# Where VectorE multiplies the gates of a finished tile by their norm, in an 8-core attention and feed-forward kernel

**Profile.** The page is one execution under the profiler, slowest core; times in us unless marked ns, Lnnn a source line. Parts: engine busy times, 40 slices in busy tenths (PEclk is TensorE's granted clock), DMA queues, the critical chain, the costliest instruction groups (busy, mean ns, idle before and its releaser), DMA issues.

```text
span 3045.4 us, 30916 instructions; the slowest of 8 cores (3024.2 to 3045.4 us)
## 1 busy us (share of the span) xinstructions
PE 2249.5 (74%) x8778; PEld 919.0 (30%) x8778; DVE 2052.4 (67%) x2985; ACT 1695.4 (56%) x1774; POOL 539.8 (18%) x666
## 2 busy tenths in 40 slices
PE   5846677676786767767677540049999999999998
PEld 0212233232232223333333210014434344443433
DVE  0238768776777777776876727787767767676763
ACT  0158887887877878778787604623232333323231
POOL 0014452432422415223253000000000000000000
PEclk8868789887887888888888765569999999999999
DMA  9600102002011020110100147403333333333232
GB/s 255 225 32 0 36 0 75 10 4 81 1 39 46 0 76 9 28 57 0 56 1 18 38 129 255 162 9 75 71 82 66 91 66 89 68 75 81 63 84 52
DMA packets 212054, 198.31 MB, mean 65 GB/s; under 512 B 171880, under 2 KB 172025, under 8 KB 207790
## 3 DMA queue, kind: packets, MB, share of 16 engines
q1 hardware_dynamic: 208942, 185.98, 22.6%
q0 software_dynamic: 2944, 10.36, 1.4%
HBM read 125.33 MB, written 33.57 MB: 52 GB/s over the span
## 4 chain that ended last, share of the span: by engine, by line
PE 53%; DVE 13%; ACT 11%; DMA 7%; DVEq 6%; issue 5%; ACTq 3%; SPq 2%; POOL 1%; POOLq 0%
PE psH L1404 15%; PE psO L1421 15%; PE psZg L901 5%; DVE So L634 4%; PE psQ L932 4%; DMA xmid<-xr 3%; PE psZv L882 3%; PE psH L1407 3%; ACT sq L798 2%; PE psR L283 2%; DMA wst<-w1T 2%; PE psZg L893 1%; ACT hbf L725 1%; DVEq L626 1%; DVEq L604 1%
## 5 line engine op out<-in xcount | busy, mean ns | idle before, releaser
L1404 PE MATMUL psH<-w1q,q1f 128*128 128x512 bf16 x2048 | 489.7, 382 | 1.1 <-ACT iar L1360 1.1
L1421 PE MATMUL psO<-w2q,q2f 128*128 128x512 bf16 x2048 | 454.4, 380 | 9.5 <-DMA q2f<-q2h 9.5
L1367 ACT ACTIVATE h_act<-psH,cB 128x1024 bf16<-128x1024 f32 x128 | 142.6, 1114 | 478.3 <-PE psH L1407 471.4
L489 POOL TENSOR_SCALAR dg<-identb,wcv_sb 128x128 f32<-128x128 bf16 x256 | 319.2, 1261 | 40.9 <-DVEq L417 24.5
L932 PE MATMUL psQ<-sq,gs_sb 128*32 128x512 bf16 x512 | 187.2, 532 | 172.6 <-ACT sq L798 172.6
L634 DVE TENSOR_TENSOR_SCAN So<-mask,psm 128x2063 bf16<-128x2063 bf16 x64 | 285.3, 4458 | 9.0
L1421 PEld LDWEIGHTS psO<-w2q,q2f 128*128 128x128 bf16 x2048 | 195.7, 98 | 247.3 <-issue 19.2
L901 PE MATMUL psZg<-zg,dg 128*128 128x512 f32 x512 | 258.3, 650 | 13.7 <-POOLq L482 13.7
L478 POOL COPY zv<-halo 128x3 f32<-128x3 f32 x64 | 95.8, 1497 | 961.2 <-ACT zg L752 961.2
L1404 PEld LDWEIGHTS psH<-w1q,q1f 128*128 128x128 bf16 x2048 | 182.4, 98 | 243.2 <-issue 56.4
L764 ACT ACTIVATE tb<-phi 128x2048 f32<-128x2048 f32 x64 | 121.9, 1905 | 144.1 <-DVE phi L592 144.1
(11 more groups left out here) (188 smaller groups left out, 3496.5 us busy)
## 6 DMA issues: line engine op xcount, KB each, us to landing
wmh<-wmod SPq DMA_DIRECT2D x16, 1536.0 KB, 24.3
x_sb<-x SPq DMA_DIRECT2D x32, 512.0 KB, 6.0
xr<-x SPq DMA_DIRECT2D x64, 256.0 KB, 3.2
xmid<-xr SPq DMA_DIRECT2D x64, 256.0 KB, 3.4
wst<-w1T SPq DMA_DIRECT2D x16, 1024.0 KB, 5.4
wst<-w2T SPq DMA_DIRECT2D x16, 1024.0 KB, 6.1
x_sb<-xmid SPq DMA_DIRECT2D x32, 512.0 KB, 3.8
out<-x_sb SPq DMA_DIRECT2D x32, 512.0 KB, 3.0
```

What stands on the lines that cost most here:

```text
L489: i = e.tensor_scalar(out=dg_sb[G % 2][:, d * 128:(d + 1) * 128], in0=ident[:], scalar1=wcv_sb[:, (8 + oc) * 4 + d: (8 + oc) * 4 + d + 1], ...
L1367: e.activation(out=h_act[:, p * D:(p + 1) * D], in_=psY[:, (p % 2) * D:(p % 2) * D + D], func=AF.Gelu, scale=col(cB[u % 4], 13))
L1404: e.matmul(ph, q1f[:, fc * 128:(fc + 1) * 128], w1q[:, fc * FF + n0:fc * FF + n0 + 512], start=(fc == 0), stop=False)
L1421: i = e.matmul(ph, q2f[:, fc * 128:(fc + 1) * 128], w2q[:, fc * D + nn * 512:fc * D + (nn + 1) * 512], start=(fc == 0), stop=(fc == 31))
```

**Timings so far.**

| | before |
|---|---|
| time, median of 3 runs | 3051.11 us |
| profiled execution, its time | 3047.03 us |
| its span on the slowest core | 3045.4 us |
| spans of the eight cores | 3024.2 to 3045.4 us |
| busy TensorE / VectorE / ScalarE / GpSimd | 74% / 67% / 56% / 18% |
| phase A, roughly | slices 4 to 24 of 40 in the page |

**Computes.**

```python
h = layernorm(x) * (1 + ca) + sa                      # ca, sa, ga, ... : rows made from c
z = causal_conv4(h @ in_proj_w)                       # 2048 + 32 columns
x_val, x_gate, s_raw = z[:, :1024], silu(z[:, 1024:2048]), z[:, 2048:]
p_w = exp(clip(score_scale * s_raw)) * time_weight    # per position and head (32 heads)
re = cumsum(p_w * poly(x_val) * cos(x_val * theta)) / den     # theta: 4 values a channel
im = cumsum(p_w * poly(x_val) * sin(x_val * theta)) / den     # den = cumsum(p_w)
rs = rsqrt(mean over a head of re**2 + im**2)         # the norm
y  = (re * rs * ns_re) @ W_re + (im * rs * ns_im) @ W_im
x  = x + ga * ((y * x_gate) @ out_proj_w)
h  = layernorm(x) * (1 + cb) + sb
x  = x + gb * quantized_ffn(h)                        # 1024 -> 4096 (gelu) -> 1024
```

**Patch.** Of the four gate products of step 1 (and of step 2) on VectorE, the first two move from ahead of the scan of group g to behind it, and the other two from behind the scan to the end of the step, behind `av_poly` and `av_yg`. No instruction is added or taken out, and no other engine's list is touched.

```diff
                     if 0 <= g + 2 < NG:
                         av_conv(e, g + 2)
-                    if tail and oc in (1, 2):
-                        av_u(e, t - 1, 4 * (oc - 1))
-                        av_u(e, t - 1, 4 * (oc - 1) + 1)
                     if oc == 6 and t + 1 < NT:
                         av_den(e, t + 1)
                     if 0 <= g < NG:
                         av_scan(e, g)
                     if tail and oc in (1, 2):
-                        av_u(e, t - 1, 4 * (oc - 1) + 2)
-                        av_u(e, t - 1, 4 * (oc - 1) + 3)
+                        av_u(e, t - 1, 4 * (oc - 1))
+                        av_u(e, t - 1, 4 * (oc - 1) + 1)
...
                         av_yg(e, g - 1)
                     if tail and oc == 0:
                         av_sarg(e, t - 1)
+                    if tail and oc in (1, 2):
+                        av_u(e, t - 1, 4 * (oc - 1) + 2)
+                        av_u(e, t - 1, 4 * (oc - 1) + 3)
```

**Estimate beforehand.** No engine was taken as full: ScalarE and VectorE pass groups back and forth, VectorE idling for the norm. Seven tiles at 10.3 us give 72 us, so 3051 - 72 = 2979 us, range 2955 to 3010.

**Outcome.** Change in run time: -1.8%.

The changed kernel took 2998.1 us, median of 4 runs (2991.25 to 3000.42), against 3051.3 us of the kernel before, median of 4 runs: a ratio of 0.9822, 95% interval 0.9805 to 0.9839, so some 53 us faster. The forecast was 2979 us, 2955 to 3010.

The account below looks back on a forecast made before the run.

Parts of the forecast that it names:

- the sign: Whole kernel: the change makes it faster, chance 0.94, with 0.03 within 0.2% and 0.03 slower.
- the cause: VectorE, steps 1 and 2: the scan, inputs ready, stands behind products waiting for the norm; going first fills that wait.
- the norm: On TensorE, what VectorE stands idle for: 9.83 us in step 1, 5.57 us in step 2, 124.3 us in all.
- The sum: Whole kernel: seven tiles with a scan beside their tail, 7 x 10.3 = 72 us, so 3051 - 72 = 2979 us.
- The bound of 14 us for steps 1 and 2: VectorE, per tile: 19.5 us over two ordinary steps, less 5.5 us for the eight products that stay, at most 14 us.
- the cut to 10.3: Steps 1 and 2: ScalarE, without a gap, sets the pace with its Ln and Exp; 10 to 12 us, say 10.3.
- the term of 10.3 us a tile: Gain from steps 1 and 2 in each of seven tiles with a scan beside their tail, 72 us in all.
- The other side: TensorE's in-order queue holds the next step's products; filled wait returns at step end: 4 us a tile, 3083 us; slower 0.03.
- The eighth tile: Last tile's tail: it has no scan beside it and gains nothing.

**Why the prediction was right in the sign and the cause, and 19 us too hopeful.**

**The cause was right.** The forecast was that the scan stood behind gate products that it does not need, and that letting it go first fills VectorE's wait with work. The main cause of the 53 us is just that: with all four products put directly behind the scan the kernel took 2997.85 us, the whole gain, and with only the last two products moved to the end of the step 3051.69 us, none of it. VectorE's wait for psX, the banks into which TensorE spreads the norm, fell from 124.3 to 18.4 us. That VectorE could not step around the waiting product is what its timeline before shows: 9.83 us idle up to 825.09, though the scan's sine and cosine had been done at 802.29. The Trainium skill's page Perfetto Trace Analysis, section "Tensor Engine Instruction (MATMUL, LD_WEIGHTS)", says that VectorE, ScalarE and GpSimd are strictly first in, first out, and that TensorE's reordering is limited: it can pull weight loads ahead. The trace agrees: the scan did not pass the waiting product, and on TensorE no projection passed the waiting squares (6.55 us).

**What it waited for was named loosely.** The forecast called it the norm. The norm itself was not late: before, ScalarE began its Exp at 815.89 and took 0.63 us, and TensorE came to spread it only at 823.86, after the squares of the group that was scanned last, for which it had waited 5.06 us, and three more items of its list (timelines of ScalarE and of TensorE before):

```profile
815.89 0.63 ACT L816 ACTIVATE sr_sb<-sr_sb 32x512 f32<-32x512 f32 x1
```

```profile
814.14 3.23 PE L932 MATMUL psQ<-sq,gs_sb 128*32 128x512 bf16 x8 [5.06 <-ACT sq L798]
...
823.86 1.98 PE L949 MATMUL psX<-sr_sb,sel_sb 32*128 32x512 f32 x4
```

It is a place in a queue, behind the squares, as the projection later had one. The sum was not hurt by it.

**The bound of 14 us for steps 1 and 2 was about right, the cut to 10.3 was not.** The bound said what VectorE could gain, and the forecast took 10.3 of it because ScalarE, with its Ln and Exp, was to set the pace. The scans of steps 1 to 3 came 12.8 us earlier a tile: ScalarE did run almost without a gap (the longest in steps 1 and 2 of the tile shown was 1.63 us), but VectorE's waits for it in these three steps only went from 1.6 to 2.3 us a tile (means of seven tiles and eight cores).

**The step that failed is the term of 10.3 us a tile as a net gain: it measured 7.4.** The forecast followed steps 1 and 2 and took the rest of the tile as it was, which put the later steps at nothing. Steps 4 to 6 took 5.4 us a tile back. VectorE now came to the residual of step 3 before TensorE had made the output projection, which stands in TensorE's list behind ScalarE's squares of the group of step 2, and those stand behind 5.2 us of layer-norm sums that the forecast had left out of ScalarE's step. VectorE waited 44.7 us there in all, 4.8 before, and the stores and loads of the residual, which chain from one half to the next, began late by as much. Three things show it. With the first projections moved to the head of TensorE's step the kernel took 2976.12 us, and the time into the scan of step 4 fell from 30.2 to 26.1 us, what it was before the change (25.9); the same move in the kernel before made it slower, 3058.37 us, so the wait belongs to the new order. With the layer-norm sums that stand in step 2 left out of the changed kernel it took 2957.14 us. And in the changed kernel itself, beside the seventh tail, where no tile is left to form sums for, the projection was in time and the gain was 13.2 us, against 6.5 beside each of the six tails that have such sums. The two misses pull opposite ways, 12.8 for 10.3 and then 5.4 for nothing: that the forecast came out no more than 19 us off is in part luck.

**ScalarE holds time back, but in another place than the forecast said.** With its 5.2 us of layer-norm sums left out of step 3 the changed kernel took 2983.03 us, 1.3 us less beside each of the six tails that had them; beside the seventh, which had none, it took 1.4 us less too. Left out of step 2, ahead of the squares that the projection queues behind, the same amount of work gave 5.7 us beside each of the six. Its work counts where it lies on the way to the projection.

**The other side was the right kind of trouble in the wrong place.** The forecast's way to a slower kernel was TensorE's list holding the next step's products behind a product put late, and the filled wait coming back at the end of the step: 3083 us. At the end of steps 1 and 2 nothing came back: the last two products of each step had no wait for psX there in any of the seven tails. A wait did come back in the next steps, and at 5.4 of the 12.8 us.

**The eighth tile** has no scan beside its tail and gained nothing, as forecast: 12.4 us of wait for psX there, before and after.

Open is what makes the scan-to-scan time of step 5 longer when the projection goes first, by 1.5 us in the changed kernel and by 1.65 in the kernel before. Waits of 0.80 and 1.04 us for the second half of the projections were seen in the tile shown; beside the seventh tail, which has neither the sums nor the layer norm of a next tile in these steps, step 5 did not grow (26.0 us against 26.2 in the changed kernel, 26.1 in both in the kernel before). No run took one of these away alone.

**What to carry to other kernels.**

When an engine stands idle for a late input, look for work further down its list that has its inputs already, and put it first; here the products put behind a scan of some 10 us, with its multiply and adds, were worth 53 us, and sending the second pair further to the end of the step was worth nothing. Then follow the engine that has become early to its next wait for somebody else, and on to the end of the loop: what it gains counts only up to the next item that another engine's list delivers, here an output projection two steps on, which took 5.4 of 12.8 us back. Work of an engine that is not full on average (ScalarE, 57% busy) can still cost its whole length in one place, 5.7 us for 5.2 here, and little or nothing one step later. And look in the trace for a place that lacks the suspected work, as the steps beside the seventh tail do here: it is a control that costs no run.

**What the runs showed of the hardware that was not expected.**

GpSimd became slower though it does the same: its 256 builds of a 128x128 diagonal took 319.2 us before and 422.5 us after, by a profile whose spans on that engine are rough. (Its 64 copies into the head of `zv` went the other way, from 95.8 to 66.1 us; all its work together grew from 539.8 to 604.5.) Four builds took 2.69 us while VectorE stood idle, and 9.38 us beside the scan and the multiply and add ahead of it (timelines of GpSimd, before and after, step 1 of the same tile):

```profile
814.77 2.69 POOL L489 TENSOR_SCALAR dg<-identb,wcv_sb 128x128 f32<-128x128 bf16 x4 [0.26 <-issue]
```

```profile
799.70 9.38 POOL L489 TENSOR_SCALAR dg<-identb,wcv_sb 128x128 f32<-128x128 bf16 x4 [0.26 <-issue]
```

Before the change they took as long in step 0, where the scan already ran beside them:

```profile
794.77 9.39 POOL L489 TENSOR_SCALAR dg<-identb,wcv_sb 128x128 f32<-128x128 bf16 x4 [0.26 <-issue]
```

The Trainium skill's page SBUF — State Buffer, section "Who interferes with whom", says that a VectorE instruction with two inputs in SBUF contends with a GpSimd instruction that reads SBUF; these rows agree (the multiply, the add and the scan each read two inputs from SBUF), and no run here shows that it is this and not something else that slows them. It cost little: VectorE's waits for what GpSimd hands to the convolution grew from 30.3 to 35.0 us in the whole run. So a wait that is filled on VectorE is also paid on GpSimd, which matters where GpSimd is the one that is short of time.
